# Four fused cross-attention layers: small values computed by query rows, norms one group later, other banks for the last heads

## The edit

The small groups' probabilities become the stationary operand and their masked values the moving one, so that the product lies by query rows. It is copied out by ScalarE and added to the heads by VectorE; the result is then turned by three transposes. With two groups, 16 heads of both (128 rows) stand in one matmul and the other four (32 rows) in a second. The layouts of small scores, masks and values follow. In layer 3 the norms of group g-2 (before: g-1) stand behind the values of group g, and those of the last two groups at the end; the very last sum leaves its third piece to TensorE. The last two units' heads are turned in the two banks of the scores. In layer 3 the small softmax stands ahead of the division by the sums in the last unit, and a Sqrt and an Exp are issued early there. The loads of two small value weights stand behind the first packing.

```diff
 def final_transpose(u):
     pe.wait_ge(o_ready, u + 1)
-    if small_groups(u):
-        pe.wait_ge(pst_copied, small_nth(u))
-        pe.wait_ge(vb_ready, small_nth(u))
     misc_free(("T", u, 0))
     for t, (c0, _) in enumerate(COLS):
-        last = mm(MI[:, t * SQ:(t + 1) * SQ], OS[:, c0:c0 + 128], IDN[0:SQ, 0:SQ],
-                  start=True, stop=(small_groups(u) == 0))
-        for k in range(small_groups(u)):
-            last = mm(MI[:, t * SQ:(t + 1) * SQ], VB[:, k, c0:c0 + 128], PST[u % 2][:, k, :],
-                      start=False, stop=(k == small_groups(u) - 1))
+        last = nc.tensor.transpose(MI[:, t * SQ:(t + 1) * SQ], OS[:, c0:c0 + 128], IDN[0:SQ, 0:SQ])
     last.then_inc(otf_ready, 1)

+def small_values(u):                                   # TensorE, step "P"
+    pe.wait_ge(pst_copied, small_nth(u))
+    pe.wait_ge(vb_ready, small_nth(u))
+    misc_free(("P", u, 0))
+    for k, (lo, hi) in enumerate(small_rows(u)):
+        c0, c1 = (0, C) if small_groups(u) == 1 else [(0, 256), (256, C)][k]
+        last = mm(MI[0:SQ, c0:c1], PST[u % 2][0:hi - lo, k, :], VB[0:hi - lo, c0:c1], start=True, stop=True)
+    last.then_inc(psm_ready, 1)
...
+def small_rows(u):
+    return [(0, 128), (128, 8 * H)] if small_groups(u) == 2 else [(0, 4 * H)]
...
+    copy(OSM[:, :], MI[0:SQ, 0:C]).then_inc(psm_copied, 1)            # ScalarE
...
+def add_small(u):                                                     # VectorE
+    dve.wait_ge(psm_copied, small_nth(u))
+    v.tensor_tensor(OS[:, :], OSM[:, :], OS[:, :], ALU.add).then_inc(o_ready, 1)
...
 # back_values
-if l == 3 and g:
-    norm(u, g - 1)
-else:
-    last.then_inc(o_done if l == 3 else pv_done, 1)
+if l == 3 and g > 1:
+    last = norm(u, g - 2, 0)
+last.then_inc(o_done if l == 3 else pv_done, 1)
...
-def norm(u, g):
+def norm(u, g, lo):
     gn = u * GROUPS + g
     nth = gn - L3 * GROUPS
-    pe.wait_ge(z_summed, nth + 1)
+    if very_last(gn):
+        pe.wait_ge(z_pair, nth + 1)
+        pe.wait_ge(z_ready, NT * nth + NT)
+    else:
+        pe.wait_ge(z_summed, nth + 1)
...
+def last_norms(u):
+    pe.wait_ge(ot_used, o_uses(u + 1) - 1)
+    norm(u, GROUPS - 2, 0)
+    norm(u, GROUPS - 1, SQ).then_inc(o_done, 1)
...
+def past_scores(u):
+    return u >= UNITS - 2
+def heads_banks(u, s):
+    if past_scores(u):
+        return SB_[0:SQ, 0, :], SB_[0:SQ, 1, :]
+    return [ST[0], OT][s][0:SQ, :], ST[1][0:SQ, :]
...
 # back_scores
-if u:
+if u and not past_scores(u - 1):
     pe.wait_ge(h_used, u)
...
 # SyncE, at the start
-for n in ("S0_v", "S1_v"):
-    load_w(n, WS[n], small_v0_in)
+elif kind == "Sv":                    # behind the first unit's packing
+    for name in ("S0_v", "S1_v"):
+        load_w(name, WS[name], small_v0_in)
```

More of the change, by code:

```diff
@@ L393, in unit_front @@
                                                    ("DVE", "segments", 0, 0) if kind == "rows" else None], "later", moves=moves)
-            for kind, us, at, moves in (("left", 2.6, 30.0, 4.0), ("x", 2.6, 30.0, 3.5), ("WO", 1.3, slots[1] + 20.0, 1.5)):
+            for kind, us, at, moves in (("left", 2.6, 30.0, 4.0), ("Sv", 1.2, 30.0, 5.4), ("x", 2.6, 30.0, 3.5), ("WO", 1.3, slots[1] + 20.0, 1.5)):
                 add("SP", kind, 0, 0, us, at, [packs[-1], packed], "later", moves=moves)
@@ L446, in unit_back @@
             b = pe("b", u, k, 0.21, [("ACT", "M2", u, 0), ring("b", u * CHUNKS + k - 2),
-                                     past("DVE", "H", u - 1) if k == 0 else None,
-                                     ("ACT", "X", 0, 1) if u == 0 and k == 0 else None])
+                                     past("DVE", "H", u - 1) if k == 0 and not past_scores(u - 1) else None,
+                                     ("DVE", "Xt", 0, 0) if u == 0 and k == 0 else None])
             gn = u * GROUPS + g - 3
@@ L458, in unit_back @@
             before = past("DVE", "o", u, burst[0] - 1) if burst[0] else past("DVE", "o3" if layer(max(u - 1, 0)) == 3 else "o", u - 1, GROUPS - 1)
-            norms = past("POOL", "z", u, NT * g - 1) if l == 3 else None
-            pv = pe("pv", u, g, len(burst) * (0.57 + 0.19 * (len(SEGS[l]) - 1)) + 0.19 * (l == 3 and g > 0),
+            norms = ("POOL", "z", u, NT * g - NT - 1) if l == 3 and g > 1 else None
+            pv = pe("pv", u, g, len(burst) * (0.57 + 0.19 * (len(SEGS[l]) - 1)) + 0.19 * (l == 3 and g > 1),
                     [e, values, ("POOL", "one", u, 0), before, norms, ("SP", "vl", u, 0) if two_segments(u) else None, ("DVE", "G", u, len(PIECES[3]) - 1) if l == 3 else None])
@@ L470, in unit_back @@
                     plan.leaves[product] = y
-                    if i:
+                    if i == 2 and very_last(u * GROUPS + g):
+                        ends = [total, product]
+                    elif i:
                         total = follow("POOL", "z", u, NT * g + i, 1.2, [product])
+                        ends = [total]
         last = ("DVE", "o", u, GROUPS - 1)
         if l == 3:
-            n = pe("n", u, GROUPS - 1, 0.2, [total, last])
-            last = follow("DVE", "o3", u, GROUPS - 1, 0.5, [n], "o")
@@ L477, in unit_back @@
-        heads = pe("H", u, 0, 0.56 * len(SEGS[l]), [last, e])
-        final = follow("DVE", "H", u, 0, [3.4, 1.6, 3.4, 2.6][l], [heads, past("PE", "T", u - 1)])
+            n = pe("n", u, GROUPS - 1, 0.4, ends + [last])
+            last = follow("DVE", "o3", u, GROUPS - 1, 0.7, [n], "o")
+        heads = pe("H", u, 0, 0.56 * len(SEGS[l]), [last, e] + ([("DVE", "s", UNITS - 1, TWOS - 1), ("DVE", "H", u - 1, 0)]
+                                                                if past_scores(u) else []))
@@ L479, in unit_back @@
         if l == 3:
-            root = follow("ACT", "sq", u, 0, 2.9, [heads], then=0.5)
-            shift = follow("DVE", "h2", u, 0, 2.5, [root, final])
+            columns = follow("DVE", "h1", u, 0, 0.9, [heads])
+            root = follow("ACT", "sq", u, 0, 2.9 if u < UNITS - 1 else 0.4, [columns])
+            shift = follow("DVE", "h2", u, 0, 2.5, [root], then=0.5)
             power = follow("ACT", "m3", u, 0, 0.3, [shift])
-            follow("DVE", "h3", u, 0, 1.3, [power, past_small("PE", "t", u)], "e")
@@ L484, in unit_back @@
-        added = []
+            last = follow("DVE", "h3", u, 0, 1.3, [power, past_small("PE", "t", u)], "e")
+        final = follow("DVE", "H", u, 0, [3.4, 1.6, 3.4, 1.8][l],
+                       [heads, past("PE", "T", u - 1), last if u == UNITS - 1 else None])
         if small_groups(u):
@@ L489, in unit_back @@
             plan.leaves[copied] = t
-            added = [copied, ready]
-        turned = pe("T", u, 0, 0.68 * (1 + small_groups(u)), [final] + added)
+            p = pe("P", u, 0, 0.63 if small_groups(u) == 2 else 0.53, [copied, ready])
+            plan.takes[p] = "misc"
+            copied = follow("ACT", "P", u, 0, 0.45, [p, past_small("DVE", "A", u)])
+            plan.leaves[copied] = p
+            final = follow("DVE", "A", u, 0, 0.48, [copied, final])
+        turned = pe("T", u, 0, 0.35, [final])
         plan.takes[turned] = "misc"
@@ L515, in setup @@
         else:
-            x = pe("X", 0, 1, 2.4, [keys])
-            plan.begin[x] = LANDED["small_v"]
+            x = pe("X", 0, 1, 2.4, [keys, ("SP", "Sv", 0, 0)])
+            plan.takes[x] = "misc"
             copied = follow("ACT", "X", 0, 1, 0.5, [x])
+            plan.leaves[copied] = x
         follow("SP", "small", i, 0, 0.65, [copied, ("SP", "x", 0, 0) if i == 0 else None], moves=0.3)
@@ L574 @@
 MISC_USES = [(kind, u, n) for _, kind, u, n in TENSOR
-             if kind in ("Q", "M", "t", "T", "R", "N", "VL") or kind == "X" and u]
+             if kind in ("Q", "M", "t", "P", "T", "R", "N", "VL") or kind == "X" and (u or n)]
 MISC_BEFORE = {use: MISC_USES[i - 1] if i else None for i, use in enumerate(MISC_USES)}
 def build(nc, ins, out_t):
-    dram_vs = nc.dram_tensor("small_v", (5, B, 4, C), F32, kind="Internal").ap()
+    dram_vs = nc.dram_tensor("small_v", (B, 5, 4, C), F32, kind="Internal").ap()
     with ExitStack() as ctx:
@@ L627, in build @@
         MP = sb("max_parts", [2 * H, 2, SQ], BF16)
[L628 to L631, removed]
+        SM = sb("small_scores", [SQ, 8 * H])
+        SM3 = [sb(f"small_scores3{p}", [SQ, 4 * H]) for p in range(3)]
+        SE = sb("small_exp", [SQ, 8 * H])
+        SP_ = sb("small_probs", [SQ, 8 * H])
         SX = sb("small_max", [SQ, 2 * H])
@@ L637, in build @@
         QS = sb("sem", [SQ, H, 4])
-        PST = [sb(f"small_probs_t{p}", [80, 2, SQ]) for p in range(2)]
-        VR = sb("small_v_rep", [80, 2, C])
-        VB = sb("small_v_blk", [80, 2, C])
+        PST = [sb(f"small_probs_t{p}", [128, 2, SQ]) for p in range(2)]
+        VR = sb("small_v_rep", [128, C])
+        VB = sb("small_v_blk", [128, C])
         ZR = sb("z_rec", [SQ, 2, H])
@@ L643, in build @@
         O2 = sb("o_second", [SQ, C])
+        OSM = sb("o_small", [SQ, C])
         OTF = sb("o_t", [128, NT, 2, SQ])
@@ L657, in build @@
```

(151 more changed lines are left out.)

105 lines of the change are left out of this document (47 added, 58 removed).

## The computation

```python
# layer 0: four separate softmax attentions, summed
out = sdpa(q, k_txt, v_txt) + sdpa(q, k_obj, v_obj) + sdpa(q, k_oth, v_oth) + sdpa(q, k_ip, v_ip)
# layer 1: text, and 4 dummy + 4 masked tokens in one softmax
out = sdpa(q, k, v) + sdpa(q, k_ip, v_ip, mask=mask_ip)
# layer 2: text and image
out = sdpa(q, k, v) + sdpa(q, k_ip, v_ip)
# layer 3: text, and 4 tokens whose scores get a semantic term
qsem = l2norm(probs_t @ text_ehs)                  # 512 wide, for each head and query
fused = attn_scores + 0.5 * (qsem @ l2norm(ip_ehs).T)
out = probs_t @ v_t + (softmax(fused) * spatial_mask) @ v_ip
# every layer
x = out @ W_out + b_out + x
```

## The kernel as it stood

| | |
|---|---|
| time, median of 3 | 1320.57 us (1319.98 to 1321.16) |
| profiled execution | 1318.59 us, span 1316.8 us |
| TensorE busy | 1251.5 us (95%) |
| VectorE, ScalarE, GpSimd busy | 684.4 (52%), 449.2 (34%), 227.3 (17%) us |
| chain that ended last | TensorE 85%, DMA 5%, SyncE's queue 4% |

### Its profile

One profiled execution on the slowest core, in us unless ns is written; L12 is line 12 of the kernel. 1 busy time (PEld: TensorE's weight loads), 2 busy tenths in 40 slices (PEclk: granted clock), 3 DMA queues, 4 the chain that ended last, 5 costly groups with the idle time before them and its releaser, 6 DMA issues.

```text
span 1316.8 us, 29891 instructions
## 1 busy us (share of the span) xinstructions
PE 1251.5 (95%) x11955; PEld 880.0 (67%) x11955; DVE 684.4 (52%) x1801; ACT 449.2 (34%) x994; POOL 227.3 (17%) x396
## 2 busy tenths in 40 slices
PE   7689999989999999999999999999999999998885
PEld 4467878767777777777777777766666656565453
DVE  1255555545655555545555555545455555545433
ACT  2134343533443434443434433323131413222130
POOL 2210202111111111110101010022222232222221
PEclk9789999989999999999999999999999999998987
DMA  9997565566576557665655574444051413120000
GB/s 264 125 183 143 90 126 88 91 158 102 81 122 93 102 85 133 104 110 85 97 87 86 89 98 77 68 49 74 12 75 46 60 39 55 29 35 2 13 1 9
DMA packets 153906, 111.45 MB, mean 85 GB/s; under 512 B 95652, under 2 KB 153700, under 8 KB 153768
## 3 DMA queue, kind: packets, MB, share of 16 engines
q1 hardware_dynamic: 123688, 76.10, 39.6%
q10 hardware_dynamic: 29632, 33.08, 9.8%
q0 software_dynamic: 448, 0.35, 0.3%
HBM read 47.25 MB, written 1.35 MB: 37 GB/s over the span
## 4 chain that ended last, share of the span: by engine, by line
PE 85%; DMA 5%; SPq 4%; issue 2%; DVE 2%; ACT 1%; ACTq 1%; POOL 1%; POOLq 0%; DVEq 0%
PE kv L1136 14%; PE kv L996 12%; PE kv L979 10%; PE scores L1050 8%; PE scores_t L1085 8%; PE o_acc L1120 7%; PE misc L1011 5%; PE kv L971 4%; PE kv L1002 3%; PE kv L990 3%; DMA q_packed<-q_parts 2%; PE misc L1174 2%; PE kv L985 2%; PE misc L1171 2%; PE o_acc L1117 2%
## 5 line engine op out<-in xcount | busy, mean ns | idle before, releaser
L1325 ACT ACTIVATE probs<-scores_t 128x448 f32<-128x448 f32 (+3 forms) x480 | 247.2, 542 | 325.6 <-PE scores_t L1085 315.5
L1548 DVE TENSOR_REDUCE neg_max<-scores 112x2 f32<-112x154 f32 (+2 forms) x480 | 304.6, 662 | 67.2 <-PE scores L1050 66.4
L1136 PE MATMUL kv<-probs,gram 128*128 128x448 f32 (+1 forms) x480 | 199.8, 554 | 0.0
L1085 PEld LDWEIGHTS scores_t<-q_packed,k_packed 100*128 100x128 bf16 (+3 forms) x1920 | 136.5, 111 | 75.6 <-issue 33.1
L1050 PE MATMUL scores<-k_packed,q_packed 96*112 96x375 bf16 x640 | 159.9, 331 | 21.6 <-DMA q_packed<-q_parts 13.8
L1085 PE MATMUL scores_t<-q_packed,k_packed 100*128 100x112 bf16 (+3 forms) x1920 | 164.6, 217 | 11.7 <-DMA q_packed<-max_parts 5.0
L1136 PEld LDWEIGHTS kv<-probs,gram 128*128 128x128 f32 (+1 forms) x480 | 85.2, 187 | 75.9 <-issue 71.0
L1620 DVE TENSOR_TENSOR gp<-kv,probs 128x448 f32<-128x448 f32 (+1 forms) x120 | 74.9, 624 | 114.5 <-PE kv L1136 114.3
L1820 POOL TENSOR_TENSOR gp<-gp 128x448 f32<-128x448 f32 x80 | 90.3, 1129 | 250.3 <-DVE gp L1620 250.3
L1545 DVE COPY small_scores<-scores 112x16 f32<-112x16 f32 (+1 forms) x240 | 40.3, 168 | 177.1 <-PE scores L1050 173.8
L1783 POOL TENSOR_TENSOR k_parts<-k_rest,k_parts 128x367 bf16<-128x367 f32 (+3 forms) x96 | 71.0, 740 | 354.7 <-ACT k_parts L1228 352.5
(11 more groups left out here) (158 smaller groups left out, 1561.5 us busy)
## 6 DMA issues: line engine op xcount, KB each, us to landing
k_packed<-k_parts SPq DMA_DIRECT2D x192, 187.5 KB, 6.9
ctx<-in_ctx ACTq DMA_DIRECT2D x32, 750.0 KB, 5.2
q_packed<-q_parts SPq DMA_DIRECT2D x186, 56.0 KB, 2.8
k_packed<-k_parts SPq DMA_DIRECT2D x192, 23.5 KB, 5.8
k_packed<-k_parts SPq DMA_DIRECT2D x192, 23.4 KB, 5.5
small_v_rep<-small_v ACTq DMA_DIRECT2D x40, 100.0 KB
q_packed<-q_parts SPq DMA_DIRECT2D x186, 14.0 KB, 2.7
wb_k<-in_S_k SPq DMA_DIRECT2D x3, 640.0 KB, 5.1
```

The source lines that it names most:

```text
L1085: last = mm(ST[n % 2][0:r, j * SQ:(j + 1) * SQ], KP[u % 3][0:XROWS, h, 128 * c:128 * c + r], QP[u % 3][0:XROWS, h, :], start=True, stop=True)
L1136: m = mm(dst[0:r, 0:4 * SQ], GM[u % 3][j][0:rj, 128 * (i - j):128 * (i - j) + r], PT[gn % 3][0:rj, j, :], start=(j == 0), stop=(j == i))
L1325: nc.scalar.activation(PT[gn % 3][0:r, c, :], ST[n % 2][0:r, 0:4 * SQ], ACT.Exp, scale=SCALE).then_inc(exp_done, 1)
L1548: last = v.tensor_reduce(MX[:, s * H + h:s * H + h + 2], SB_[0:SQ, :, t0:t1], AX.X, ALU.max, negate=True)
```

## Expected

The prediction took TensorE to bound the kernel from the second unit to the last, so its saved time leaves the total: 1320.6 - 20 - 9 - 3 gives about 1289 us, range 1276 to 1303.

## On the chip

Change in run time: +1.0%.

The time after is 1333.78 us (median; 1332.18 to 1335.98) against 1320.28 us for the kernel before on the same chip: ratio 1.0104, 95% interval 1.0086 to 1.0121. It is 1.0% slower; 1289 us was predicted. The profiled execution took 1333.12 us, with a span of 1331.3 us.

The account below looks back on a forecast made before the run.

Parts of the forecast that it names:

- At the start I count 3 us: At the start, two weight loads of 640 KB move from ahead of the packing: 3 of 13.8 us of waiting saved.
- Turning the results by transposes, 20 us predicted: In every unit, three transposes and small values by query rows replace the turning matmuls on TensorE: 20 us saved.
- The end, 9 us predicted: At the end, later norms and the scores' banks remove TensorE waits, the small softmax adds perhaps 1 us: 9 us saved.
- the 29 predicted: The predicted saving without the start: 20 us from turning the results and 9 us at the end.
- The rival that was named: In 24 units TensorE stands 1.5 us for the shared bank's copy (36 us): about 1325 us; chance of slower 0.04.

## Review

### Why the prediction was wrong

The main cause is the order in which the planner now puts TensorE's work; it costs 37 us, more than all that the change saves: with all else as in the change, and only the planner's charge for one load cut to almost nothing, the kernel took 1296.5 us instead of 1333.8. The change moves the load of two small weights (1.28 MB) from the very start to behind the first packing, and charges that load in the planner's model to SyncE's queue, ahead of the keys of unit 1. The planner's order then tips: TensorE makes up to 14 pieces of keys and values of the next unit but one before it turns a unit's maxima, where it made one to three. As the traces show it, the packing of those keys fills the DMA engines just when the small transfers of the maxima have to land, and little work is left for TensorE meanwhile. Its back scores wait 30.3 us for the maxima instead of 5.0. With this start undone and all else kept the kernel took 1293.1 us; with the start alone on the kernel before it took 1355.7 us, against 1319.4.

- **"At the start I count 3 us" is the step that failed.** The prediction took 3 us off the 13.8 us that the first scores wait for packed queries, as if the move only took a transfer out of their way. With the load late but almost free in the plan, scores still waited 13.6 us for packed queries (12.1 in the change as it stands), and the kernel took 1296.5 us, no better than with the load early (1293.1). In the change as it stands the start costs 40.7 us (1333.8 - 1293.1). One altered entry in the plan altered the order of what follows it, and the sum had held that order fixed: where it took 3 us off, the runs show 40.7 added.
- **What a wait costs is more than its length.** Between the kernel after and the one with its start undone, TensorE's instructions are the same in number (11,707); it is idle 88.0 us against 63.6, and busy 1243.3 us against 1229.4. The 24 us of idle time equal the growth of the wait for the maxima (30.3 against 5.9 us); the other waits differ both ways and cancel. The 14 us of busy time go with a mean granted clock of 0.968 against 0.982: behind a stall of 7.5 us the granted clock was 0.69 for the next 5 us.
- **Turning the results by transposes, 20 us predicted, was right in sum.** Three transposes take 0.29 us (0.4 predicted), the product of two small groups 0.81 (0.65), of one 0.72 (0.55). By these a unit with two groups saves 0.9 us of 2.0, one with one group 0.3 of 1.3, one with none 0.37 of 0.66; times 16, 8 and 8 units that is 20 us. Between the results of units 0 and 1 and those of units 26 and 27, where these sizes make 16.8 us, the kernel with the old start is 18.0 us faster (933.8 against 951.8).
- **The end, 9 us predicted, was right.** From the result of units 26 and 27 to the end of the span the change takes 195.5 us instead of 206.2: 10.7 us less, of which the turning of the last four units is 1.2; that leaves 9.5, a remainder that was not run by itself. The wait of the norms for GpSimd fell from 7.0 to 0.5 us.
- **The beginning is worse even with the old start.** All but the start was worth 26.3 us and not the 29 predicted: with the old start the result of units 0 and 1 still comes 5.0 us later than in the kernel before (163.8 against 158.8 us). Of that, 3.6 us are one wait of scores (7.6 us instead of 4.0) for which the trace names no cause; the rest stays open. These are single executions: in the kernel with the late load that costs the plan nothing the three stretches are 170.3, 933.9 and 195.2 us, so it is the beginning that varies.
- **The rival that was named, the one shared bank with another user in 24 units, was not the cause.** The kernel with all those users and the old start is 26 us faster than the one before. That its 1325 us lies near the 1333.8 measured is chance.

Why the maxima land late is read from the trace. In two units of the kernel before, the DMA engines' share was 0.24 and 0.07 while the maxima were under way, and the back scores began 6.4 and 6.8 us after the end of their issue without a wait for them, and the next packing of keys began only after that; in the same units of the kernel after the share was 1.14 and 1.18, and the back scores could start only 12.1 and 8.1 us after it. The Trainium skill, "DMA: Bandwidth & Descriptors", section "Queues, rings and completion order", says that SyncE's and ScalarE's queues are rings on the same 16 DMA engines, which take turns between the rings packet by packet. The late landings under a full share agree with that; how the packets took turns is not shown by any run here. In the unit of the longest stall a 750 KB load of context was issued on ScalarE's own queue 0.8 us ahead of the maxima, in unit 4 no such load had been issued for 37 us, and ScalarE's queue took 2.8% of the engines' time, yet the maxima landed late; how much each of the two kinds of traffic adds in the longest stall was not separated.

### What to carry to other kernels

Where a planner orders the instructions, a change of one early cost can change the order of much that follows: compare the order of the engine that bounds the kernel before counting the gain, and try the change with the old order kept. Look for small transfers on the path (here 8.8 KB of maxima) and ask what bulk traffic the new order puts beside them and how much work is left to cover them. A stall of the engine that bounds the kernel can be paid a second time in its granted clock: here 14 us of busy time beside 24 us of stalls.

### What the runs showed of the hardware that was not expected

Two transfers of 8.8 KB, which before had landed within 6.4 and 6.8 us of the end of their issue, let the back scores start only 8.1 and 12.1 us after it beside full DMA engines (share 1.18 and 1.14). With 24 us more of stalls went 14 us more of TensorE's busy time for the same instructions, at a mean granted clock of 0.968 against 0.982. A transpose of f32 data, 112 x 128, took 0.10 us of the chain (three in 0.29), an f32 matmul of the same shape 0.22.
